# State-space phase of a two-layer network: gate by pairs of tiles, second norm's rows tile by tile

## What was changed

Two tiles make a pair. First moments and root are taken per pair, the gate's matmuls are 256 columns wide, one half of the gate's columns in each of two consecutive steps, both in one bank, so that one product on VectorE applies both halves; the outputs are taken one tile a step. The steps of all this move (last line of the first block), and the second norm's rows are normalised one tile a step instead of four after the root. The buffer of turned tiles holds four pairs instead of three sequences.

```diff
-        CUMS, YS, KEPT = 3, 8, 3
+        CUMS, YS, KEPT = 3, 8, 4
+        PAIR, PAIRS = 2, NT // 2
+        WIDE = PAIR * P
...
-        FINISH, MOMENTS, NORMALISE, TURN, GATE = 1, 4, 6, 7, 11
-        FIRST_GATES, GATES = ((0, 0), (0, 0)), ((0, 1), (2, 2))
-        ADD, ROOT1, TURN1, ROUTE, LOGITS = 0, 1, 3, 4, 5
-        STEPS = range(-1, NT - TILES + GATE + 8 + LOGITS + 1)
+        FINISH, MOMENTS, NORMALISE, TURN, GATE, APPLY, OUT = 1, 2, 4, 5, 7, 9, 10
+        ADD = OUT + TILES - PAIR + 2
+        ROOT1, NORM1, TURN1, ROUTE, LOGITS = ADD + 1, ADD + 2, ADD + 7, ADD + 9, ADD + 10
+        STEPS = range(-1, NT - TILES + LOGITS + 1)
...
+        def pair_due(i, lag):
+            p, c = divmod(i - lag, PAIR)
+            return p if c == 0 and 0 <= p < PAIRS else None
...
-                def root(n):
+                def root(p):
...
-                    nc.gpsimd.tensor_tensor(rstd[:, u, :], var_eps[:, u, :], core.minus_half[:, 0:TILES], ALU.pow).then_inc(s.rstd_done, 1)
+                    nc.gpsimd.tensor_tensor(rstd[:, u, :], var_eps[:, u, :], core.minus_half[:, 0:PAIR], ALU.pow).then_inc(s.rstd_done, 1)
...
+                def normalise1(tile):
+                    n, c = divmod(tile, TILES)
                     pool.wait_ge(s.rstd1_done, n + 1)
-                    for c in range(TILES):
-                        tile = n * TILES + c
-                        nc.gpsimd.tensor_scalar(core.xn2[:, tile, 0:P], core.x[:, tile * P:(tile + 1) * P], mean_var1[:, u, c, 0:1],
-                                                rstd1[:, u, c:c + 1], ALU.subtract, ALU.mult).then_inc(s.norm1_done, 1)
+                    nc.gpsimd.tensor_scalar(core.xn2[:, tile, 0:P], core.x[:, tile * P:(tile + 1) * P], mean_var1[:, n % 2, c, 0:1],
+                                            rstd1[:, n % 2, c:c + 1], ALU.subtract, ALU.mult).then_inc(s.norm1_done, 1)
...
-                    for n in next_due(i, ROOT1):
+                    if (n := due(i, ROOT1)) is not None:
                         root1(n)
+                    if 0 <= i - NORM1 < NT:
+                        normalise1(i - NORM1)
...
-                def gate(n, m, k):
-                    pe.wait_ge(s.yT_done, TILES * (n + 1))
-                    wait(pe, s.gated_done, 2 * (n - 1) + m + 1)
-                    last = nc.tensor.matmul(ps_gate[m][:, :], w_gate[:, (2 * k + m) * P:(2 * k + m + 1) * P], yT[:, n % KEPT, k, :],
-                                            start=(k == 0), stop=(k == 1))
+                def gate(p, m):
+                    pe.wait_ge(s.yT_done, PAIR * (p + 1))
+                    wait(pe, s.gated_done, p - 1)
+                    for k in range(2):
+                        last = nc.tensor.matmul(ps_gate[p % 2][:, m * WIDE:(m + 1) * WIDE], w_gate[:, (2 * k + m) * P:(2 * k + m + 1) * P],
+                                                yT[:, p % KEPT, k, :], start=(k == 0), stop=(k == 1))
+                    last.then_inc(s.gate_mm, 1)
...
-                def out(n, tiles):
-                    pe.wait_ge(s.gated_done, 2 * n + 2)
+                def out(p, c):
+                    n, half = divmod(p, 2)
+                    pe.wait_ge(s.gated_done, p + 1)
...
+                    for half in range(PAIR):
+                        if (p := pair_due(i, GATE + half)) is not None:
+                            gate(p, half)
+                    for half in range(PAIR):
+                        if (p := pair_due(i, OUT + half)) is not None:
+                            out(p, half)
...
-                def squash(n, m):
-                    act.wait_ge(s.gate_mm, 2 * n + m + 1)
-                    nc.scalar.activation(ps_gate[m][:, :], ps_gate[m][:, :], ACT.Tanh, bias=half_bias[:, m:m + 1],
-                                         scale=0.5).then_inc(s.tanh_done, 1)
+                def squash(p):
+                    for m in range(2):
+                        act.wait_ge(s.gate_mm, 2 * p + 2)
+                        bank = ps_gate[p % 2][:, m * WIDE:(m + 1) * WIDE]
+                        nc.scalar.activation(bank, bank, ACT.Tanh, bias=half_bias[:, m:m + 1], scale=0.5).then_inc(s.tanh_done, 1)
...
-                def apply_gate(n, m):
-                    dve.wait_ge(s.tanh_done, 2 * n + m + 1)
-                    if m == 0:
-                        dve.wait_ge(s.gate_mm, 2 * n + 2)
-                    nc.vector.scalar_tensor_tensor(yT[:, n % KEPT, m, :], ps_gate[m][:, :], 1.0, yT[:, n % KEPT, m, :],
-                                                   ALU.add, ALU.mult).then_inc(s.gated_done, 1)
+                def apply_gate(p):
+                    dve.wait_ge(s.tanh_done, 2 * p + 2)
+                    here = yT[:, p % KEPT, :, :].rearrange("p k d -> p (k d)")
+                    nc.vector.scalar_tensor_tensor(here, ps_gate[p % 2][:, :], 1.0, here, ALU.add, ALU.mult).then_inc(s.gated_done, 1)
```

More of the change, by code:

```diff
@@ L738, in ssm_phase @@
         stats = sb("stats", [P, YS, 6])
[L739 to L742, removed]
+        mean_var = sb("mean_var", [P, 2, PAIR, 2])
+        var_eps = sb("var_eps", [P, 2, PAIR])
+        rstd = sb("rstd", [P, 2, PAIR])
+        yT = sb("yT", [P, KEPT, 2, WIDE])
         decays = sb("decays", [P, 2, HEADS, CHUNK])
@@ L770, in due @@
             return n if c == 0 and 0 <= n < BATCH else None
[L772 to L785, removed]
         with nc.Block() as block:
@@ L807, in mix @@
                     nc.gpsimd.tensor_tensor(inter[:, t % 2, :], inter[:, t % 2, :], x_d[:, t % 2, :], ALU.add).then_inc(s.mixed, 1)
-                def root(n):
[L810 to L814, removed]
-                    nc.gpsimd.tensor_tensor(rstd[:, u, :], var_eps[:, u, :], core.minus_half[:, 0:TILES], ALU.pow).then_inc(s.rstd_done, 1)
+                def root(p):
+                    u = p % 2
+                    pool.wait_ge(s.mv_done, PAIR * (p + 1))
+                    nc.gpsimd.tensor_tensor(var_eps[:, u, :], mean_var[:, u, :, 1], core.eps[:, 0:PAIR], ALU.add).then_inc(s.vareps_done, 1)
+                    pool.wait_ge(s.vareps_done, p + 1)
+                    wait(pool, s.norm_done, PAIR * (p - 1))
+                    nc.gpsimd.tensor_tensor(rstd[:, u, :], var_eps[:, u, :], core.minus_half[:, 0:PAIR], ALU.pow).then_inc(s.rstd_done, 1)
                 def root1(n):
@@ L835, in _ @@
                         skip(i + 1)
-                    if (n := due(i, MOMENTS)) is not None:
-                        root(n)
-                    for n in next_due(i, ROOT1):
+                    if (p := pair_due(i, MOMENTS)) is not None:
+                        root(p)
+                    if (n := due(i, ROOT1)) is not None:
                         root1(n)
+                    if 0 <= i - NORM1 < NT:
+                        normalise1(i - NORM1)
             @block.tensor
@@ L887, in turn @@
                     last.then_inc(s.turned, 1)
-                def gate(n, m, k):
-                    pe.wait_ge(s.yT_done, TILES * (n + 1))
-                    wait(pe, s.gated_done, 2 * (n - 1) + m + 1)
-                    last = nc.tensor.matmul(ps_gate[m][:, :], w_gate[:, (2 * k + m) * P:(2 * k + m + 1) * P], yT[:, n % KEPT, k, :],
-                                            start=(k == 0), stop=(k == 1))
-                    if k:
-                        last.then_inc(s.gate_mm, 1)
-                def out(n, tiles):
-                    pe.wait_ge(s.gated_done, 2 * n + 2)
-                    wait(pe, s.added, n)
[L900 to L905, removed]
+                def gate(p, m):
[8 more added lines that the diff above has]
+                    pe.wait_ge(s.gated_done, p + 1)
+                    wait(pe, s.added, n)
+                    at = half * PAIR + c
+                    for k in range(2):
+                        last = nc.tensor.matmul(ps_out[:, at * P:(at + 1) * P], yT[:, p % KEPT, k, c * P:(c + 1) * P],
+                                                half_out[:, k * P:(k + 1) * P], start=(k == 0 and at == 0), stop=(k == 1),
+                                                skip_group_check=True)
+                    if c == PAIR - 1:
+                        last.then_inc(s.out_done, 1)
                 def turn1(n):
@@ L932, in _ @@
                         outputs(i)
[L933 to L940, removed]
+                    for half in range(PAIR):
[4 more added lines that the diff above has]
+                            out(p, half)
+                    if (n := due(i, TURN1)) is not None:
                         turn1(n)
-                    for n in next_due(i, ROUTE):
+                    if (n := due(i, ROUTE)) is not None:
                         route(n)
@@ L955, in keep @@
                 def keep(t):
-                    n, c = divmod(t, TILES)
+                    p, c = divmod(t, PAIR)
                     act.wait_ge(s.turned, t + 1)
-                    wait(act, s.out_done, 2 * (n - KEPT + 1))
+                    wait(act, s.out_done, p - KEPT + 1)
                     for k in range(2):
```

(49 more changed lines are left out.)

## The computation

```python
y = scan(x, B, C, dt)                        # state space, 8 heads of 32
mu = y.mean(-1, keepdims=True)
var = ((y - mu) ** 2).mean(-1, keepdims=True)
y = (y - mu) * rsqrt(var + 1e-5) * ln_gamma + ln_beta
gate = sigmoid(y @ W_gate.T + b_gate)
y = gate * y
attn0 = concatenate([mlp_skip, y], -1) @ W_out.T
x = x + attn0 + ffn0(xn)
xn = layernorm(x)                            # the second norm
...
logits = xn @ gate_w.T + gate_b              # router of the second layer
top1 = argmax(logits, -1)
```

## Baseline

| | |
|---|---|
| median of three runs | 828.2 us (825.07 to 831.37) |
| the profiled execution, its own time | 834.01 us |
| its span in the profile | 832.2 us |
| TensorE matmul (PE) busy | 698.8 us, 84% |
| VectorE (DVE) busy | 528.6 us, 64% |
| ScalarE (ACT) busy | 439.2 us, 53% |
| GpSimd (POOL) busy | 327.2 us, 39% |
| TensorE's granted clock, mean of the span | 0.888 of full speed |

### Its profile

How to read it: one execution, slowest core, us unless ns; L and a number is a source line. 1 busy time by engine, 2 the same in 40 slices (tenths; PEclk the granted TensorE clock), 3 DMA queues, 4 the chain that set the end, 5 groups by cost and what they waited for, 6 DMA issues and landing times. The chain is left out here.

```text
span 832.2 us, 21206 instructions
## 1 busy us (share of the span) xinstructions
PE 698.8 (84%) x7851; PEld 512.1 (62%) x7851; DVE 528.6 (64%) x1508; ACT 439.2 (53%) x1268; POOL 327.2 (39%) x402
## 2 busy tenths in 40 slices
PE   0889999978898599999898658888886699948996
PEld 0457777654555367656565526666665487748995
DVE  2366656437888667455655369899998366625664
ACT  0454457344556366645554118999998344513442
POOL 1001000001211344353555657767665157644454
PEclk9999999989999855657879859999999599989998
DMA  7267746592000122111200000000000810017662
GB/s 222 49 161 145 157 109 112 97 268 62 0 1 1 55 83 69 52 39 47 57 15 2 0 1 16 19 17 24 22 27 4 273 42 33 29 45 240 184 173 67
DMA packets 50357, 62.82 MB, mean 75 GB/s; under 512 B 5566, under 2 KB 30400, under 8 KB 50128
## 3 DMA queue, kind: packets, MB, share of 16 engines
q1 hardware_dynamic: 46960, 55.10, 25.4%
q0 software_dynamic: 3296, 6.37, 2.3%
HBM read 49.50 MB, written 12.40 MB: 74 GB/s over the span
## 5 line engine op out<-in xcount | busy, mean ns | idle before, releaser
L1371 ACT ACTIVATE at_probs<-banks,at_least 128x96 f32<-128x96 f32 (+1 forms) x512 | 123.2, 385 | 23.4 <-DVE at_least L1409 13.0
L210 PEld LDWEIGHTS banks<-w,f_gated 128*128 128x128 f32 x576 | 73.0, 192 | 26.3 <-issue 23.4
L199 PE MATMUL banks<-xnT,w 128*128 128x512 f32 x144 | 76.6, 631 | 2.6 <-ACT f_gated L303 2.6
L210 PE MATMUL banks<-w,f_gated 128*128 128x128 f32 x576 | 73.2, 275 | 0.0
L951 ACT ACTIVATE ss_decays<-ss_cum_spread,minus_cum 128x64 f32<-128x64 f32 x256 | 64.2, 338 | 9.6 <-DVE ss_weights L1005 9.6
L303 ACT ACTIVATE f_hidden<-banks 128x512 f32<-128x512 f32 x64 | 37.8, 598 | 54.9 <-PE banks L199 54.5
L1418 DVE STREAM_TRANSPOSE at_probsT<-at_probs 128x768 f32<-128x768 f32 x64 | 62.0, 968 | 4.7 <-ACT at_probs L1371 4.5
L877 PEld LDWEIGHTS banks<-x_tokens,ss_weights 64*64 64x64 f32 x1024 | 49.1, 193 | 20.8 <-issue 17.1
L1292 PE MATMUL banks<-at_k_pairs,at_q_heads 64*128 64x192 f32 x512 | 58.7, 350 | 2.3 <-issue 1.6
L699 DVE SCALAR_TENSOR_TENSOR sc_summed<-banks,c,sc_summed 128x509 f32<-128x509 f32 (+5 forms) x72 | 50.0, 742 | 12.6 <-ACT sc_summed L630 11.3
L1793 POOL DMA_INDIRECT out<-e_y,expert_x x39 | 38.1, 978 | 43.4 <-DVE e_y L1869 43.4
(11 more groups left out here) (240 smaller groups left out, 1623.4 us busy)
## 6 DMA issues: line engine op xcount, KB each, us to landing
late<-gates_by_expert SPq DMA_DIRECT2D x14, 1024.0 KB, 13.7
expert_up<-in_w_up SPq DMA_DIRECT2D x39, 258.0 KB, 2.7
ss_cum_spread<-cum_rows SPq DMA_DIRECT2D x64, 128.0 KB, 2.9
sorted_x<-zeros SPq DMA_DIRECT2D x1, 2574.0 KB, 16.8
sorted_rows<-zeros SPq DMA_DIRECT2D x1, 2496.0 KB, 22.9
expert_x<-sorted_x SPq DMA_DIRECT2D x9, 264.0 KB, 6.7
e_residual<-sorted_rows SPq DMA_DIRECT2D x9, 256.0 KB, 4.2
x<-in_x SPq DMA_DIRECT2D x8, 256.0 KB, 7.2
```

What stands on the lines that cost most here:

```text
L199: nc.tensor.matmul(ps_up[(n * UPS + m) % 4][:, :], w_up[:, m * P:(m + 1) * P], core.xnT[:, n * SEQ:(n + 1) * SEQ], start=True, stop=True). ...
L210: last = nc.tensor.matmul(ps_down[n % 2][:, c * P:(c + 1) * P], held[:, c * P:(c + 1) * P], w_down[:, m * P:(m + 1) * P], start=(m == 0 an ...
L1371: last = nc.scalar.activation(probs[:, z % PROBS, u, g * KEYS + lo:g * KEYS + hi], ps_score(z)[:, g // 2, u, g % 2, lo:hi], ACT.Exp, bias= ...
```

## On the chip

The edit saved 4.0% of the run time.

The changed kernel takes 795.7 us (median of four runs, 792.71 to 804.61) against 826.9 us before; the ratio is 0.960, with an interval of 0.954 to 0.965. The ratio leaves out the run of 804.61 us, which fell in a slower state; the two medians alone would give 0.962. The profiled execution of the changed kernel is the fastest of its four, 792.7 us with a span of 790.8; the profiled one of before lies some 7 us above its kernel's median. So the two traces stand 41.4 us apart, more than the medians' 31, and the lengths of stages read from them overstate the gain by about a third.

A forecast was written before the change was run, and what follows sets the result against it. The prediction had TensorE pace the tiles, with no gain there, and the GpSimd's queue bound the drain: 11.9 + 6 + 1.5 + 4.5 = 24 us, 15 less than now. Likeliest was 813 us, 8 in 10 between 801 and 826.

The forecast's parts named there:

- the drain: From the last tile's y to the last maximum of the logits: 39.1 us before, predicted 24, 15 less.
- one queue of the GpSimd: In the drain, the GpSimd's queue is what is then longest; 11.9 + 6 + 1.5 + 4.5 = 24 us.
- The row normalisations: On the GpSimd after the last y: about 15 normalisations of 0.794 us, 11.9 us.
- the roots: On the GpSimd after the last y: four, one for the pair, three for sequences, at 1.5 us each, 6 us.
- the time to the first root: In the drain: about 1.5 us pass before the first root can start.
- the stretch from the last row to the last maximum: At the drain's end, from the last normalisation's end to the last maximum: 4.5 us before, said to stay.
- the step that failed: During the tiles: TensorE sets the pace, its columns stay the same in narrower matmuls; no gain was counted.
- The rival: During the tiles: evenly spread gates keep TensorE at half clock, about 843 us; slower by over 1% had 0.09.
- The rival's own sum: Windows from 296 to 441 us: 139 us busy at about 0.63 become some 174, giving about 843 us.
- VectorE's wait for the mixed term: During the tiles: 18 us, shrinks as four normalisations no longer precede the term; largely off the path, counted 0.

## Looking back

### Why the prediction was right in its direction and wrong in its size

The forecast was 813 us, between 801 and 826; measured were 795.7, 31 us less than before instead of 15. The main cause is TensorE's clock: during the tiles (from the first tile's y to the last's) it was granted half clock (1.2 GHz) for 96.0 us before and for 30.4 after, in the two traces. The prediction was right that the kernel gets faster and right about one of the two places, the drain (from the last tile's y to the last router maximum). The drain alone, 10.8 us shorter, would have given some 816 us, close to the forecast; what made the kernel faster than the range is a gain that the prediction did not have.

**The drain.** The prediction took it from 39.1 to 24 us, as one queue of the GpSimd that never runs empty. It went to 28.3 us, 10.8 less instead of 15. The row normalisations took 12.6 us (11.9 said), the roots 5.0 (6), the time to the first root 1.3 (1.5) and the stretch from the last row to the last maximum 5.1 (4.5). What the sum left out are 4.4 us in which the GpSimd waits for the second norm's moments, once 1.55 and once 2.82 us. The drain of before had two such waits as well, 6.83 and 2.43 us.

**The tiles: the step that failed.** The prediction said that TensorE sets the pace during the tiles, that its columns stay the same, and counted no gain there. Pace and columns were as said: length times granted clock is 96 us before and 101 after. But the tiles went from 143.8 to 115.9 us, 27.9 less, because TensorE spent 65.6 us less of them at half clock. The prediction took the clock of the kernel before as given, as if it belonged to the work. It does not.

The Trainium skill, "TensorE: Matmul & The Clock Gate", Part 1, says that "the default state is throttled, and activity releases the throttle". In the changed kernel's trace TensorE was busy without a gap for the first 24.0 us of the tiles, and was granted half clock for all of them; on that stretch the trace does not bear the sentence out. By the section "Terms" of the same page of the Trainium skill the loss is the time at the lower clock times one half; the 65.6 us less at half clock would then be worth 33 us, an estimate. The trace agrees roughly: 27.9 us were measured, with some 5 us more of work at full clock in the tiles (101 against 96).

**The rival had the right mechanism and the wrong sign.** The strongest way to a slower kernel was said to be that evenly spread gates keep TensorE at half clock. They did the reverse. With everything of the change kept, but the gates of a sequence put back into one step of four and its outputs into two, the kernel took 828.3 us, the time of before, with 98.0 us at half clock and a drain still of 29.0 us. So the even gates, with the shorter waits that go with them, are what the gain stands on; the pairs for moments and roots and the spread rows, which that kernel kept, do not bring it without them. The rival's own sum has a slip besides: TensorE's busy time in the tiles before was at 0.65 to 0.66 of full clock by its windows, not at 0.63, and at half clock throughout would have given some 850 us rather than 843.

**What the spreading of the GpSimd's rows does.** The prediction expected VectorE's wait for the mixed term, which the GpSimd delivers, to shrink, and to be worth 0. The wait shrank from 18.0 to 11.2 us. With the rows put back to four at once, all else as changed, the kernel took 812.5 us, half of the gain lost: TensorE waits 1.55 us for a y, falls to half clock, and stays there for 17 us. Done alone in the kernel before, one row a step gave 834.8 us, 0.9% slower, although the wait fell to 7.6 us; with the gates put back into one step of four it fell to 5.4 us, and nothing was gained. So the shorter wait was worth something only together with the even gates, and there mostly through the clock: with the rows four at once TensorE idled 4.0 us more in the tiles and was at half clock for 31 us more.

**How it comes about, as far as shown.** In the kernel before, the three falls to half clock inside the tiles come behind a gap in TensorE's work, 1.5 us near 339, 0.9 near 372 and 2.6 near 407 us. A gap is not needed: in the kernel before with one row a step TensorE was busy for 10 us without a gap, then fell at 395.5 us and stayed at half clock for 34.5 us. The stretches end within gate matmuls, or in or shortly behind outputs and turns. By the sequence, the way back took 27.5, 13.5 and 17 us, and 10 to 17 us with the changed kernel's gates lumped again; with a gate half and one tile's outputs in nearly every step it took 3.5 us in the changed kernel. Even gates do not make this sure: with the rows four at once, where the gates are as even, the stretches lasted 17, 3.5 and 24 us.

The first rise came after 24 us instead of 38, and the first gate comes four steps earlier. How much of this the change brings is open: the changed kernel with four extra tanhs on ScalarE behind those of every second pair does the same up to the second pair's gates, and rose only after 41.5 us; it still took 800.2 us. So 14 of the 65.6 us, worth 7 us of time, may be chance of the one trace. Adding a wide matmul ahead of every turn in the kernel before raised the clock from 0.67 to 0.75 and cost 1.2%, part of its own time paid back.

**What stays open.** With the gates by the sequence TensorE also waited longer (1.75 us for rows that stand behind tanhs and exponentials on ScalarE). Reordering ScalarE to remove that wait made another, 2.36 us for y, and 845.1 us; the four extra tanhs in the changed kernel made waits of only 0.6 us. So how the loss divides between more falls (five in the tiles instead of two) and slower returns, and how much of each comes from the waits or from the lumped gates, is not settled.

### What to carry to other kernels

Where TensorE is busy all through a stage, read the granted clock beside the busy share before counting a change there as zero: length times clock tells whether the work or the clock makes the stage long. Spreading TensorE's large matmuls evenly over the steps can be worth more than the waits that the same edit removes. And a lump on a side engine can cost more than the wait that it makes: with the four rows at once TensorE waited 6.9 us in all instead of 2.8, and the tiles took 17.2 us longer. A change in a wait is therefore not a measure of its worth: with the gates by the sequence VectorE waited only 5.4 us for the mixed term, and that kernel was no faster than the one before with 18.0.

### What was not expected of the hardware

In the eight traces TensorE stayed at half clock through the first 24 to 44.5 us of the tiles, in which the profile has it busy almost without a gap, with matmuls of 64x32, 16x64 and 16x256 and, from the sixth or eighth step on, a turn per tile; in each kernel the first rise came only within the gate matmuls or in the 2 us behind them. The moment of that first rise varies by itself: the changed kernel rose 24 us after the first y, the one with the extra tanhs 41.5 us after it, though the two differ only from the second pair's gates on. Falls behind a gap were common, but the kernel with extra tanhs fell near 391 and 408 us with no half microsecond in the 5 us before in which it idled more than 0.15 us, and the kernel before with one row a step fell at 395.5 us behind 10 us without any.
